# A DLRM interaction kernel: tile 0's rows gathered, turned and copied in two halves of 64 samples

## The edit

The gathers of tile 0 are issued for 64 samples at a time: 21 for the first half, 21 for the second, and then 21 whole ones for tile 1. The first half is tripled, turned (16 transposes of 64 rows) and copied by ScalarE in two copies; its 11 source DMAs wait for it alone. The second half is tripled and turned after the last group of chunk 0 and copied by ScalarE then, and its source DMAs start after that. VectorE's two copies of tile 0 go. Tile 1 is turned in the third chunk of tile 0 instead of the second; the turning of the other tiles stays in the second chunk of the tile before.

```diff
@@ the lots' place
 def lot_slots(t, c):
-            return c == 1 and t + 1 < TILES
+            return c == (2 if t == 0 else 1) and t + 1 < TILES
@@ SyncE
             def bring_sources(t, h):
-                sp.wait_ge(turned_copied, LOTS * (t + 1))
+                sp.wait_ge(turned_copied, LOTS // 2 * (h + 1) if t == 0 else LOTS * (t + 1))
...
+            sp.dma_start(half_ids_sb[:, :], ids[0, BT // 2:BT, :]).then_inc(half_ids_loaded, 16)
@@ GpSimd
+            def gather_half(h, f):
+                rows = slice(BT // 2 * h, BT // 2 * (h + 1))
+                pool.indirect_dma_start(
+                    rows_sb[0][rows, f, :], None, tables[f],
+                    bass.IndirectOffsetOnAxis(ap=(ids_sb[0:BT // 2, 0, f:f + 1] if h == 0 else half_ids_sb[:, f:f + 1]),
+                                              axis=0))\
+                    .then_inc((half_gathered, gathered[0])[h], 16)
+
-            for t in range(HOT_EARLY):
-                pool.wait_ge(first_ids_loaded[t], 16)
+            pool.wait_ge(first_ids_loaded[0], 16)
+            for h in range(2):
+                if h == 1:
+                    pool.wait_ge(half_ids_loaded, 16)
                 for f in range(HOT_FIRST, F):
-                    gather(t, f)
+                    gather_half(h, f)
+            pool.wait_ge(first_ids_loaded[1], 16)
+            for f in range(HOT_FIRST, F):
+                gather(1, f)
@@ ScalarE
+            def triple_half(h):
+
+                act.wait_ge((half_gathered, gathered[0])[h], gathers(0))
+                if h == 0:
+                    act.wait_ge(hot_summed, hot_count(0))
+                rows = slice(BT // 2 * h, BT // 2 * (h + 1))
+                once = rows_sb[0][rows, 0:F, :].rearrange("p f d -> p (f d)").rearrange("p (g x) -> p g x", g=1)
+                act.activation(rows_sb[0][rows, F:ROWS, :].rearrange("p (g f) d -> p g (f d)", g=2),
+                               once.to_broadcast([BT // 2, 2, F * D]), ACT.Copy)\
+                   .then_inc((half_tripled, rows_tripled)[h], 1)
+
+            def copy_half(h, i):
+
+                act.wait_ge(turned, 2 * h + i + 1)
+                to = x_sb[0][:, COLS // 2 * h:COLS // 2 * (h + 1)].rearrange("p (b d) -> p b d", d=D)
+                act.activation(to[:, :, D // 2 * i:D // 2 * (i + 1)],
+                               first_turned_ps[h][i][0:ROWS, :].rearrange("p (d b) -> p b d", d=D // 2),
+                               ACT.Copy).then_inc(turned_copied, 1)
...
-            triple_rows(0)
-            for lot in range(LOTS // 2):
-                copy_lot(0, lot, first_turned_ps[lot])
+            triple_half(0)
+            copy_half(0, 0)
+            copy_half(0, 1)
...
+                if n == 0:
+                    triple_half(1)
                 copy_h1t(n)
+                if n == 0:
+                    copy_half(1, 0)
+                    copy_half(1, 1)
@@ VectorE
-            for lot in range(LOTS // 2, LOTS):
-                dve.wait_ge(turned, lot + 1)
-                dve.tensor_copy(x_sb[0][:, :].rearrange("p (b d) -> p b d", d=D)[:, :, LOT * lot:LOT * (lot + 1)],
-                                first_turned_ps[lot][0:ROWS, :].rearrange("p (d b) -> p b d", d=LOT))\
-                   .then_inc(turned_copied, 1)
@@ TensorE
+            def turn_half(h):
+                pe.wait_ge((half_tripled, rows_tripled)[h], 1)
+                rows = slice(BT // 2 * h, BT // 2 * (h + 1))
+                for i in range(2):
+                    for d in range(D // 2):
+                        last = pe.transpose(first_turned_ps[h][i][0:ROWS, BT // 2 * d:BT // 2 * (d + 1)],
+                                            rows_sb[0][rows, :, D // 2 * i + d], ident_sb[rows, rows])
+                    last.then_inc(turned, 1)
...
-            for lot in range(LOTS):
-                turn_lot(0, lot, first_turned_ps[lot])
-            pe.wait_ge(turned_copied, LOTS)
+            turn_half(0)
+            pe.wait_ge(turned_copied, LOTS // 2)
...
+                    if t == 0:
+                        pe.wait_ge(turned_copied, LOTS)
                     turn_lot(t + 1, 0, work_ps)
...
+                if n == 0:
+                    pe.wait_ge(spread_ready, 1)
+                    turn_half(1)
```

More of the change, by code:

```diff
@@ L92, in build @@
         ctx_sb = sb("ctx_sb", [CTX, BATCH])
+        half_ids_sb = sb("half_ids_sb", [BT // 2, F], i32)
         ids_sb = sb("ids_sb", [BT, TILES, F], i32)
@@ L131, in build @@
         last_m2_ps = [h1t_ps[i].rearrange("p g h -> p (g h)") for i in range(2)]
-        first_turned_ps = last_m2_ps + [work_ps[:, :], top_ps[:, :]]
+        first_turned_ps = [last_m2_ps, [work_ps[:, :], top_ps[:, :]]]
         first_ps = [work_ps[:, :], top_ps[:, :]] + [gram_ps[:, q, :] for q in range(QUARTERS)]
@@ L143, in build @@
         top_loaded = sem("top_loaded")
+        half_ids_loaded = sem("half_ids_loaded")
+        half_gathered = sem("half_gathered")
+        half_tripled = sem("half_tripled")
         gathered = [sem(f"gathered{p}") for p in range(2)]
@@ L632, in turn_x @@
                 if m % 2 == 0:
-                    pe.wait_ge(turned_copied, LOTS * (t + 1))
+                    pe.wait_ge(turned_copied, LOTS // 2 if t == 0 else LOTS * (t + 1))
                 for g in range(2 * GROUPS):
```

## The program it belongs to

```python
# 1024 samples, 39 fields, rows of 16 floats, all float32
e = jnp.stack([tbl_f[ids[:, f]] for f in range(39)], axis=1)      # 1024 x 39 x 16
h = e
for W in (W0, W1):                                                # 128 x (39 * 39), 128 x (39 * 128)
    h = jnp.einsum('bfd,bqd,hfq->bhd', e, h, W.reshape(128, 39, -1))
    outs.append(h)
z = jnp.sum(jnp.concatenate(outs, axis=1), axis=2)                # 1024 x 256
h = jnp.concatenate([z, dense_ctx], axis=1)                       # + 16 dense
h = relu(h @ W_top1 + b_top1)                                     # 272 x 512
h = relu(h @ W_top2 + b_top2)                                     # 512 x 256
y = h @ W_top3                                                    # 256 x 1
```

## Baseline

| what | before |
|---|---|
| median of 3 runs | 474.92 us (471.12 to 475.11) |
| profiled execution | 472.32 us, span 470.5 us |
| PE busy | 433.7 us (92%) |
| GpSimd busy | 235.7 us (50%) |
| VectorE busy, ScalarE busy | 194.2 us, 119.6 us |
| PE busy from 30 to 46, from 46 to 62 us | 4.44 of 16 us, 11.57 of 16 us |
| PE busy from 64.5 to 150 us | all of it |

### Profiler output for the unedited kernel

One profiled execution on the slowest core, in us unless ns is written; L12 is line 12 of the kernel. 1 busy time (PEld: TensorE's weight loads), 2 busy tenths in 40 slices (PEclk: granted clock), 3 DMA queues, 4 the chain that ended last, 5 costly groups with the idle time before them and its releaser, 6 DMA issues.

```text
span 470.5 us, 9644 instructions
## 1 busy us (share of the span) xinstructions
PE 433.7 (92%) x4240; PEld 413.6 (88%) x4240; DVE 194.2 (41%) x268; ACT 119.6 (25%) x185; POOL 235.7 (50%) x220
## 2 busy tenths in 40 slices
PE   0671799999999999999999999999999999999988
PEld 0570699999999999999999999999999999999976
DVE  1881734760447214750457115740468034613000
ACT  3220033312332124213332133113241132212211
POOL 5777877877777777776587627771000000000000
PEclk9985599999999999999999999999999999999989
DMA  7935634630364106520363006520460015300000
GB/s 265 377 101 125 166 84 106 173 97 8 73 164 107 40 6 170 143 63 8 90 169 115 7 23 159 134 63 2 113 168 22 1 47 158 99 1 1 1 1 0
DMA packets 20268, 42.99 MB, mean 91 GB/s; under 512 B 7825, under 2 KB 11409, under 8 KB 19842
## 3 DMA queue, kind: packets, MB, share of 16 engines
q1 hardware_dynamic: 13314, 40.59, 30.0%
q0 software_dynamic: 6912, 1.78, 3.8%
HBM read 14.23 MB, written 0.00 MB: 30 GB/s over the span
## 4 chain that ended last, share of the span: by engine, by line
PE 85%; POOL 9%; issue 3%; DMA 1%; ACT 1%; POOLq 0%
PE h1t_ps L545 42%; PE top_ps L569 15%; POOL rows_sb L264 9%; PE gram_ps L559 7%; PE work_ps L625 5%; PE work_ps L644 3%; PE top_ps L587 3%; PE top_ps L580 2%; PE top_ps L578 2%; PE work_ps L636 2%; PE top_ps L579 1%; DMA rows_sb<-tbl,ids_sb 1%; PE top_ps L594 1%; DMA ids_sb<-ids 0%; PE gram_ps L603 0%
## 5 line engine op out<-in xcount | busy, mean ns | idle before, releaser
L264 POOL DMA_INDIRECT rows_sb<-tbl,ids_sb x216 | 235.5, 1090 | 83.5 <-issue 64.9
L545 PE MATMUL h1t_ps<-w_sb,prods 117*128 117x128 f32 (+1 forms) x1792 | 222.0, 280 | 13.7 <-DVE prods L426 13.7
L545 PEld LDWEIGHTS h1t_ps<-w_sb,prods 117*128 117x128 f32 (+1 forms) x1792 | 210.8, 194 | 17.8 <-issue 9.9
L426 DVE TENSOR_TENSOR prods<-source_sb,x_sb 117x512 f32<-117x512 f32 x64 | 58.9, 954 | 162.4 <-PE h1t_ps L545 145.0
L569 PE MATMUL top_ps<-gram,w_sb 128*128 128x128 f32 x624 | 72.6, 279 | 1.4 <-ACT gram L295 1.4
L569 PEld LDWEIGHTS top_ps<-gram,w_sb 128*128 128x128 f32 x624 | 71.8, 195 | 1.5 <-ACT gram L295 1.5
L426 DVE TENSOR_TENSOR prods<-source_sb 117x1024 f32<-117x1024 f32 x64 | 58.2, 950 | 0.0
L295 ACT ACTIVATE gram<-gram_ps 128x1280 f32<-128x1280 f32 x32 | 39.6, 1237 | 58.0 <-PE gram_ps L559 58.0
L284 ACT ACTIVATE h1t_sb<-h1t_ps 128x512 f32<-128x512 f32 x32 | 19.1, 597 | 120.3 <-PE h1t_ps L545 117.2
L559 PE MATMUL gram_ps<-spread,h1t_sb 32*128 32x80 f32 x1024 | 36.3, 278 | 0.7 <-ACT h1t_sb L284 0.7
L559 PEld LDWEIGHTS gram_ps<-spread,h1t_sb 32*128 32x128 f32 x1024 | 31.4, 186 | 4.6 <-ACT h1t_sb L284 0.9
(11 more groups left out here) (60 smaller groups left out, 237.8 us busy)
## 6 DMA issues: line engine op xcount, KB each, us to landing
source_sb<-x_sb SPq DMA_DIRECT2D x176, 156.0 KB
hot_near<-hot_ids SPq DMA_DIRECT2D x6, 640.0 KB, 3.9
rows_sb<-tbl,ids_sb POOLq DMA_INDIRECT x216
w_sb<-w SPq DMA_DIRECT2D x1, 2496.0 KB, 12.7
prods<-hot_ids SPq DMA_DIRECT2D x2, 1152.0 KB, 8.7
hot_tab_sb<-hot_tab SPq DMA_DIRECT2D x1, 644.0 KB, 8.3
hot_tab_sb<-hot_tab SPq DMA_DIRECT2D x1, 640.0 KB, 7.5
wt1z_sb<-w_top1z SPq DMA_DIRECT2D x1, 512.0 KB
```

The source lines that it names most:

```text
L264: pool.indirect_dma_start(rows_sb[t % 2][:, f, :], None, tables[f], bass.IndirectOffsetOnAxis(ap=ids_sb[:, t, f:f + 1], axis=0)).then_inc( ...
L426: dve.tensor_tensor(to[0:ROWS, k:k + many, :], part[0:ROWS, low:low + many, :], one.to_broadcast([ROWS, many, CHUNK]), ALU.mult).then_inc( ...
L545: last = pe.matmul(h1t_ps[n % 2][:, g, :], at, w0_sb[0:rows_of(k), k, :], start=(k == 0), stop=(k == NP - 1))
```

## Measured

Slower: a run takes 6.1% more time than it did.

| what | before | after |
|---|---|---|
| median | 473.35 us (4 runs) | 502.22 us (500.34 to 503.23, 4 runs) |
| profiled execution | 472.32 us, span 470.5 us | 503.23 us, span 501.4 us |
| PE busy | 433.7 us | 450.1 us |
| GpSimd busy | 235.7 us | 254.8 us |
| mean granted clock of TensorE | 0.967 | 0.935 |

The ratio is 1.0608, 95% interval [1.0542, 1.0673]: the change costs about 29 us.

The account below looks back on a forecast made before the run. The prediction took the gathers and the way from a turned tile to its products to pace the start. It summed 475 + 23 - 1 to about 497 us and predicted 496 us, range 484 to 503.

Parts of the forecast that it names:

- a gather of 64 rows costs nearly what one of 128 does: On GpSimd: halving a gather's rows hardly cuts its 1.31 us, so tile 1's last gather ends near 84 us, not 57.7.
- the turning of tile 1 starts near 89 us: On TensorE: tile 1's turn waits for its gathers' landing and tripling near 89 us, 24 us later than before.
- the waits for sources are worth only some 10 us when the gathers are cheap: If a 64-row gather cost half, only the two source waits would remain: some 10 us, giving 485 us.
- the way from the turn to the products: Tile 1's chunk 0: one chunk of 7.5 us lies before it, so TensorE waits for sources at 110.5 us.
- the term of 23 us: Delay at tile 1's first product: 111.5 us against 88 before, counted as 23 us late.
- the 1 to 2 us that halved copies and transposes give back: Tile 0's halved copies and transposes save 1 to 2 us, entered in the sum as minus 1.
- its base of 475: Starting time of the sum, 475 us, to which the delay was added.

## Afterwards

### Why the prediction was right, and where its sum fell short

**The main cause: two chains make tile 1 late, and each alone is nearly enough.** The change leaves TensorE about 25 us behind when it comes to the products of tile 1 (113.05 against about 88.4 us). Nothing makes up for that, since TensorE is busy nearly all the time from there to the end. One chain is GpSimd's: 21 more gathers move the start of tile 1's last gather from 57.7 to 85.5 us. The other is the way from a turned tile to its products: 12 to 13 us, which now has to fit twice behind a single chunk of 8 to 10 us (the second half of tile 0 before its chunk 2; and tile 1, turned a chunk later, before its chunk 0). With tile 0 gathered whole and the rest of the change kept, the kernel took 498.7 us; with tile 1 turned in the second chunk and the halved gathers kept, 497.0 us; with both put back, and only tile 0's turn, copies and source DMAs in halves, 482.6 us; the kernel before took 471.9 us beside them. The changed kernel took 502.2 us, beside 473.4 us for the kernel before. So the halved turn alone costs 10.8 us; on top of it the halved gathers alone cost 14.4 us, the later turn of tile 1 alone 16.1 us, and both together only about 20 us. Neither is the cause by itself: put back alone, each gave 3 to 5 us.

**Right: a gather of 64 rows costs nearly what one of 128 does.** Its median is 903 ns against 944 ns. The first half of the rows therefore arrived hardly sooner than the whole tile had: tripling began at 30.06 us instead of 30.96, and the second half came 29 us behind it. The Trainium skill (DMA: Bandwidth & Descriptors, "Anatomy of one DMA") says of the step in which descriptors are made that many can be emitted before the extra cost shows. The 903 and 944 ns, GpSimd's own time for 64 and 128 rows, agree.

**Right, in part by luck: the turning of tile 1 starts near 89 us.** It started at 89.55 us, and the gathers ended the wait before it as forecast. But the steps to it were off, and they cancelled. The prediction took 57.74 us for the end of the 42nd gather, where it is its start, and so 1.31 us for each where the rows give 1.34. It put tile 1's last gather near 84 us, and that one started at 85.47. From there to the turn it allowed 5 us, where its own rows have 6.6 (57.74 to 64.37); it took 4.1 us, because the last gather landed 2.67 us after its start and not 5.22 as before.

**Wrong: that the waits for sources are worth only some 10 us when the gathers are cheap.** The prediction gave 485 us for halved gathers at half the price. With 21 whole gathers for tile 0, which occupy GpSimd no longer than that, the kernel took 498.7 us, 27 us over the kernel before (471.9), and tile 1's turn still started at 85.67 us. The two waits were there as thought, 5.4 and 5.6 us. Not in the estimate were the second half's transposes among the chunks (3.4 us) and the work at the lower clock behind each wait: 23 us of work at 0.50 (78.6 to 90.6 and 109.1 to 121.4 us, less a wait of 0.9), some 12 us by an estimate from these stretches, a part of it at the pace of VectorE's products. This did not move the forecast, which went by the dear gathers.

**Right: the way from the turn to the products shows again at chunk 0 of tile 1.** TensorE waited 5.57 us there; the second group of sources was used 12.2 us after the turn (13.2 us before). The prediction's 12.5 us for tile 0 counts from the end of the copy; from the end of the turn (35.96 to 49.15 us) tile 0 too took 13.2 us before, and its second half 12.5 us after. With the turn back in the second chunk the wait at chunk 0 of tile 1 was gone. The Trainium skill (the same page, "Issuing engines are not separate DMA queues") calls the time to initiate a DMA usually small beside the DMA itself. Here one issue of about 0.9 us is a fifth of the 4.4 us that the last one took to land. But eight of them stand in a row before it: 7.1 of the 11.5 us from the first issue (100.27) to the use (111.77).

**Too small: the term of 23 us had no price for the clock.** The sum counted the waits and took all work at its old length. At the first matmuls of tile 1 that need the late sources the delay was about 24.6 us, near the 23; by the end of the span it was 30.9 us. The granted clock was 1.00 through 80 to 128 us before; after, it stood near 0.5, the lower of TensorE's two levels (1.2 GHz), from 78 to 95 us and again from 113 to 122 us, each time from about the end of a wait of 4 to 6 us. Tile 1's turn took 10.1 us instead of 8.1, and the work behind 113 us ran long. The kernel with tile 1 turned in the second chunk stood at the same place at 113 us without a wait there, and was 4.2 us ahead when layer2 of tile 0 began: 1.4 us at first, mostly the pace of VectorE's products, and 2.8 us by the clock. Its time is 5.2 us less. At the end of the span the last matmuls ran at the lower clock too (16 of them in 3.10 us instead of 2.00), some 1.6 us more. That was so in only one other of the five kernels with the halved turn, and why is open. Filling the waits with matmuls kept the clock up only in part and bought no time (501.3 us in the median). Its four runs took 497.8 us at a mean clock of 0.959 up to 504.7 us at 0.942. So the time goes with the clock, but that the change's loss could have been saved is not shown. The Trainium skill (TensorE: Matmul & The Clock Gate, "What's actually happening") has the lower level as the default that activity lifts; the falls at the waits that ended at 77.84 and 113.05 us agree. A third fall, at 64.4 us, had only 0.7 us of idle time in the 12 us before it.

**Wrong: the 1 to 2 us that halved copies and transposes give back.** Chunk 0 of tile 0 did start 1.8 us sooner (48.62 against 50.43 us), but this ended in the wait for the gathers. And the second half's transposes cost: 16 of 64 rows took 3.4 us, hardly less than 16 of 128 rows (3.6 us), in a place where TensorE is busy and not, as before, idle. That and the clock are what is left, 482.6 against 471.9 us, when both the gathers and the chunk are put back: 3.4 us and an estimated 6.8 us (13.6 us of work at a clock of 0.50). This split was read from the trace and not tried by itself.

The forecast was 496 us, 21 us over its base of 475; measured were 502.2 us, 29 us over the kernel before (473.4). The delay was missed by 8 us and the time by 6, because the base was 1.6 us too high.

### What to carry to other kernels

Cutting a load in two brings the first half sooner only if an instruction costs by its size: read one instruction's cost for the smaller size before counting on it, and look at what queues behind the extra instructions. When two chains end nearly together, undoing one shows almost nothing; put both back before calling either harmless. A new wait on the bottleneck engine is paid beyond its own length when the clock falls with it, so a sum of the waits that do not hide one another leaves out what the clock costs (here some 6 us of 29).

### What the runs showed of the hardware that was not expected

TensorE's clock fell about where the second half's transposes ended, though TensorE had hardly been idle. With the halved gathers and the turn in the second chunk, it was busy all of 58 to 66 us and went on without a gap from the transposes (60.36 to 63.76 us) to the matmuls, and still:

```profile
60.00:62.00 2.00, 2.00 (x13) 1.88 (x12) 0.00 (x0) 0.60 (x1) 1.61 (x2) 1.00 0.11 8
62.00:64.00 2.00, 2.00 (x11) 1.93 (x12) 0.00 (x0) 0.81 (x2) 1.39 (x3) 1.00 0.06 4
64.00:66.00 2.00, 2.00 (x14) 1.78 (x12) 0.00 (x0) 0.39 (x1) 1.70 (x2) 0.69 0.20 35
66.00:68.00 2.00, 2.00 (x33) 1.80 (x32) 0.00 (x0) 0.00 (x0) 1.39 (x3) 0.50 0.64 170
```

It did so in four of the five kernels that turn tile 0 in halves: by the windows the clock fell between 63.2 and 65.8 us, and the transposes ended between 63.4 and 64.6 us. It did not in the one with whole gathers and the turn in the third chunk (1.00 from 60 to 74 us). Each kernel was traced once, and why not there stays open.
